# The passage from attention to the experts: the last batch's rows in a freed key stack, one addition on another engine, and unread products on TensorE

## The chip, the cores and the metric

One NeuronCore of a Trainium2 chip runs the whole kernel. The metric is the device time of one execution in microseconds (us); the median of several runs counts. The profile is of one execution of its own, and its times count from the start of its span.

## The reference, cut to what matters

The input x has 8 batches of 512 rows of 256 numbers. A block of attention with adaptive normalization comes first, then a mixture of 16 experts:

```python
h = layernorm(x) * (1 + ca) + sa          # ca, sa, ga, cb, sb, gb: per batch, from silu(c) @ wmod
x = x + ga * attention(h)                 # local windows, plus a gated remote part; ends with out @ w_out
h = layernorm(x) * (1 + cb) + sb
x = x + gb * experts(h)                   # all 4096 rows: logits h @ gate_w.T, one expert a row,
                                          # at most 320 rows an expert, relu(h @ w1) @ w2
```

A row's place in its expert's list is the count of earlier rows with the same expert, so routing is done batch by batch in order, and no expert can start before the last batch has been routed.

## The kernel before

The kernel has two blocks, and all engines meet between them. The first does attention, second norm and routing for one batch after the other; the second goes through the 16 experts.

**First block.** Its order is written out by hand. There are ten steps: "pro", "first" (batch 0), "mid" (batches 1 to 6), "last" (batch 7) and "epi", and each has 17 slots. `SLOT_JOBS` names the jobs of TensorE in each slot; the letter ahead of the point tells whose batch: A projects the next batch (s + 1), C and L do the remote and local part of the present one (s), D finishes the one before (s - 1). Each engine walks through the same slots; `head` functions add what is no job of the ring. So in step "epi" only the D jobs of batch 7 are left: OT (transposes of o, slot 1), WO (the product with w_out, slot 4), H (transposes of the normalized rows h2, slots 10 and 11), LG (logits: 16 instructions of 16 columns, each with an fp32 weight load of 128x128, slot 12), and LOC (counting of the places, slot 15). Results go through a ring of three PSUM banks (`RING`); `S1` and `S2` are four further banks for the scores.

What the other engines do in "epi", in order:

- Slot 0: `add_latent` adds the remote part `rm` to the local part `o`, two of four row tiles on VectorE (j = 0), two on GpSimd (j = 1). SP waits for the store and the scatter of batch 6 (`x1_stored`, `scattered`), then loads x once more into the `x1` columns of the tile `rows` (`xres_in`) and a broadcast of the batch's modulation into `mod_bc` (`modbc_in`). Slot 1: SP loads expert 1's weights into the room of a query stack.
- WO: VectorE multiplies each bank by ga out of `mod_bc` (line L956), adds x (`add_residual`, L443) and gathers the statistics of the norm (`last_stats`); GpSimd computes 1/deviation, VectorE applies it with cb and sb (`last_norm`, L985 and L990). SP stores x1.
- ScalarE copies the banks of OT and H into `d_t`; LG and LOC are read by VectorE (L997 and after, up to `slot_i`, L1030). Then GpSimd scatters the rows of `rows` with four indirect DMAs into `expert_in` (L1249) and waits for them; the block ends.

`rows` is a single tile [128, 4, 515], for all batches: h2, x1 and three columns (ROW_P, ROW_T, ROW_G) in each row. The key stacks `k_st[0]` and `k_st[1]` serve even and odd batches; batch 7 uses the second one, so `k_st[0]` is not read any more once batch 6's scores are done (`s2_full` of batch 6).

**Second block.** SP first loads the rows of expert 0 (`xg`). TensorE transposes them (L1509), ScalarE and VectorE split them and the weights into two parts (`xt_h`, `xt_l`, `w_h`, `w_l`), and then TensorE does 48 products up and 48 down for each expert (L1516), with `h_h`, `h_l` split between them by ScalarE and VectorE. The next expert's weights are loaded and split meanwhile.

Of the kernel before, what the change touches and what calls it, by code (L numbers as in the profile page):

```python
# [13 lines left out]
P = 128  # L14
# [111 lines left out]
def adaln_moe_kernel(nc, x, wq, wk, wv, wgq, wgk, wgv, r_out, gl_w, gr_w, w_out, gate_w, w1, w2, c_in, wmod, out):  # L126
# [11 lines left out]
    with top:  # L138
# [22 lines left out]
        with att:  # L161
# [96 lines left out]
            k_st = [sb(f"k_stack{i}", [KS_ROWS + 3, W + H * S], BF16) for i in range(2)]  # L258
# [39 lines left out]
            h2, x1 = rows[:, :, 0:D], rows[:, :, ROW_X:ROW_X + D]  # L298
            mod_rows = rows[0:B * 4 * KD, 0, 0:P]
            mod_bc = sb("mod_bc", [P, 3, D])  # L300
            turn = sb("turn", [1, 1])
# [40 lines left out]
            ao_ready, x1_ready, x1_stored = sig("attn_out_ready", 2), sig("x1_ready", 2), sig("x1_stored", 1, 16)  # L342
            xres_in, modbc_in = sig("x_again_in", 1, 16), sig("mod_bc_in", 1, 16)
# [102 lines left out]
            def modulate(eng, ns, b):  # L446
                for j in range(2):
                    eng.wait_ge(h2n_ready.sem, h2n_ready.at(b, j + 1))
                    h = h2[:, 2 * j:2 * j + 2, :]
# [4 lines left out]
            with nc.Block() as block:  # L454
# [3 lines left out]
                def _(pe):  # L458
# [119 lines left out]
                    def job_H(job, b, p, j):  # L578
                        pe.wait_ge(h2_ready.sem, h2_ready.at(b, j + 1))
                        pair_tr(job, h2, j)  # L580
# [101 lines left out]

                    def head(kind, s, c, slot):
                        if kind in ("first", "mid", "last"):
# [34 lines left out]
                    prelude()  # L719
                    steps(Run(pe, {"T": job_T, "Q": job_Q, "K": job_K, "GQ": job_GQ, "V": job_V, "GK": job_GK, "GV": job_GV,  # L720
# [129 lines left out]
                def _(dve):  # L850
# [111 lines left out]
                    def second_stats(b):  # L962
                        dve.wait_ge(x1_ready.sem, x1_ready.at(b, 2))
                        norm_stats(dve, x1, b, ln2_chain, var2_ready)

                    def second_norm(b):
                        norm_apply(dve, x1, h2, b, rstd2_ready, h2n_ready, 2)

                    def last_stats(b, j):

                        dve.wait_ge(x1_ready.sem, x1_ready.at(b, j + 1))
                        for t in (2 * j, 2 * j + 1):
                            v.bn_stats(ln_raw[:, t, :], x1[:, t, :]).then_inc(ln2_chain.sem, 1)
# [8 lines left out]
                    def last_norm(b):  # L982

                        for t in range(NT):
                            v.scalar_tensor_tensor(h2[:, t, :], x1[:, t, :], ln_mv[:, t, 0:1], mod_bc[:, 1, :], ALU.subtract, ALU.mult  # L985
                                                   ).then_inc(h2s_ready.sem, 1)
                        dve.wait_ge(rstd2_ready.sem, rstd2_ready.at(b, 1))
                        for t in range(NT):
                            dve.wait_ge(h2s_ready.sem, t + 1)
                            last = v.scalar_tensor_tensor(h2[:, t, :], h2[:, t, :], ln_rs[:, t:t + 1], mod_bc[:, 2, :], ALU.mult, ALU.add)  # L990
# [3 lines left out]
                    def job_LG(job, b, p, j):  # L994
# [17 lines left out]
                        v.reciprocal(rows[:, :, ROW_P], rt[:, 2, :])  # L1012
                        v.tensor_scalar(rows[:, :, ROW_T], rows[:, :, ROW_T], float(S), None, ALU.add)
                        v.tensor_scalar(rows[:, :, ROW_G], rows[:, :, ROW_G], 4.0, None, ALU.add)
# [203 lines left out]
                def _(pool):  # L1218
# [23 lines left out]
                    def job_LOC(job, b, p, j):  # L1242
# [5 lines left out]
                        for t in range(NT):  # L1248
                            g.indirect_dma_start(xs_d, bass.IndirectOffsetOnAxis(slot_i[p][:, t:t + 1], 0), rows[:, t, :], None,  # L1249
                                                 bounds_check=SLOTS - 1, oob_is_err=False).then_inc(scattered.sem, 16)  # L1250
# [56 lines left out]
                def _(sp):  # L1307
# [43 lines left out]
                    def head(kind, s, c, slot):  # L1351
# [29 lines left out]
                        if kind in ("mid", "last", "epi"):  # L1381
                            b, p = s - 1, 1 - c
                            if slot == 0:
# [3 lines left out]
                                sp.dma_start(x1[:, :, :], xv[b]).then_inc(xres_in.sem, 16)  # L1387
# [354 lines left out]
```

## Time and profile before

| | us |
|---|---|
| median of 3 runs | 768.4 (768.17 to 768.66) |
| profiled execution, its own time | 769.4 |
| its span, first to last instruction | 767.7 |
| TensorE busy | 662.1 (86% of the span) |
| VectorE busy | 538.0 (70%) |
| ScalarE busy | 414.2 (54%) |
| GpSimd busy | 346.9 (45%) |
| granted TensorE clock, mean | 0.927 of full |

A busy share is an average over both blocks; what sets the time has to be read from the stretch that the change touches. The first block ends and the second begins near 499.5 us of the span. In the rows, PE is TensorE, PEld its weight loads, DVE VectorE, ACT ScalarE, POOL GpSimd, and SPq the DMA queue of SP; L and a number is a line of the kernel before.

### The profile page before, as it was taken

The numbers are of one execution on the slowest core, as the hardware profiler recorded it, in microseconds if no ns is written. First come the engines' busy times: TensorE is split into PE (matmuls) and PEld (weight loads), VectorE is DVE, ScalarE is ACT, GpSimd is POOL, SyncE is SP. The second block draws the span as 40 slices with busy tenths as digits, with TensorE's granted clock in tenths as the row PEclk, the third lists the DMA queues.
The fourth block names the chain that finished last, engine by engine and source line by source line (L and its number), as shares of the span: only waits on it lengthen the run. The fifth ranks groups of instructions, "written<-read, shape, count | busy, mean of one in ns | idle before, by whom it ended". The sixth has DMA issues, their size and how long they took to land. (4 is left out here: it accounts for less than half of the span.)

```text
span 767.7 us, 22569 instructions
## 1 busy us (share of the span) xinstructions
PE 662.1 (86%) x8943; PEld 575.6 (75%) x8943; DVE 538.0 (70%) x1475; ACT 414.2 (54%) x864; POOL 346.9 (45%) x354
## 2 busy tenths in 40 slices
PE   4676899899899899898998695369999999999995
PEld 3555677677778677686777564269999999999994
DVE  6835487778988889889877364286677756776662
ACT  3304666556766667666665561064556546564550
POOL 3201124334335354343453243224757766677756
PEclk9857899889999999999999778579999999999998
DMA  7751984935435356163361237175676766666411
GB/s 210 204 129 47 232 213 130 277 112 174 138 122 150 93 176 172 60 188 111 129 187 57 88 117 238 56 229 188 214 232 190 237 198 221 208 212 212 144 45 47
DMA packets 99050, 122.56 MB, mean 160 GB/s; under 512 B 8973, under 2 KB 87912, under 8 KB 98962
## 3 DMA queue, kind: packets, MB, share of 16 engines
q1 hardware_dynamic: 79186, 92.88, 41.4%
q0 software_dynamic: 6656, 17.89, 6.3%
q10 hardware_dynamic: 13120, 10.55, 5.2%
q8 instruction: 64, 1.05, 0.6%
q14 instruction: 24, 0.20, 0.1%
HBM read 64.31 MB, written 28.45 MB: 121 GB/s over the span
## 5 line engine op out<-in xcount | busy, mean ns | idle before, releaser
L831 ACT ACTIVATE p_t<-bank 128x512 f32<-128x512 f32 x128 | 76.3, 596 | 92.9 <-PE bank L652 92.7
L1632 DVE SCALAR_TENSOR_TENSOR h_l<-bank,h_h 128x320 fp32r<-128x320 f32 x128 | 62.4, 488 | 72.4 <-ACT h_h L1593 68.7
L1223 POOL TENSOR_TENSOR parts<-rest,parts 128x512 bf16<-128x512 f32 x32 | 37.2, 1164 | 109.3 <-DVE parts L893 109.3
L1035 DVE TENSOR_REDUCE nmx<-bank 128x4 f32<-128x384 f32 x128 | 66.6, 549 | 23.6 <-PE bank L619 23.1
L1516 PE MATMUL bank<-h_h,w_h 128*128 128x320 f32 x256 | 80.5, 314 | 1.9 <-DVE h_l L1632 0.7
L1516 PE MATMUL bank<-xt_h,w_h 128*128 128x320 f32 x256 | 79.9, 312 | 1.5 <-DVE xt_l L1627 1.5
L1516 PE MATMUL bank<-xt_h,w_l 128*128 128x320 f32 x256 | 79.6, 311 | 0.0
L1516 PE MATMUL bank<-xt_l,w_h 128*128 128x320 f32 x256 | 79.6, 311 | 0.0
L1516 PE MATMUL bank<-h_l,w_h 128*128 128x320 f32 x256 | 79.1, 309 | 0.0
L1516 PE MATMUL bank<-h_h,w_l 128*128 128x320 f32 x256 | 79.1, 309 | 0.0
L794 ACT ACTIVATE bank<-mask_k 128x512 f32<-128x512 bf16 x126 | 75.6, 600 | 0.7
L1593 ACT ACTIVATE h_h<-bank 128x320 fp32r<-128x320 f32 x128 | 56.1, 438 | 30.8 <-PE bank L1516 30.8
L615 PE MATMUL bank<-mask_q,ident_b 128*32 128x384 bf16 x512 | 47.4, 360 | 25.5 <-DVE nmx L1035 16.7
L1688 POOL DMA_INDIRECT gb<-mod_rows,gate_row x48 | 59.5, 1240 | 17.7 <-issue 17.4
L652 PE MATMUL bank<-q_stack_or_weights,k_stack 99*128 99x64 bf16 x1024 | 54.0, 198 | 8.1 <-issue 3.5
L1601 ACT ACTIVATE y_t<-bank 128x320 f32<-128x320 f32 x32 | 14.0, 438 | 83.2 <-PE bank L1516 83.2
L652 PEld LDWEIGHTS bank<-q_stack_or_weights,k_stack 99*128 99x128 bf16 x1024 | 41.0, 101 | 20.8 <-issue 6.0
L1693 POOL DMA_INDIRECT out_rows<-y_s,token x48 | 47.4, 988 | 18.6 <-issue 18.6
L1235 POOL TENSOR_TENSOR sr<-sr,rstat 128x128 f32<-128x128 f32 (+3 forms) x32 | 23.1, 723 | 67.2 <-DVE rstat L929 67.2
L1516 PEld LDWEIGHTS bank<-h_h,w_h 128*128 128x128 f32 x256 | 48.0, 188 | 5.5 <-issue 5.5
L619 PEld LDWEIGHTS bank<-k_stack,q_stack_or_weights 96*32 96x32 bf16 x2048 | 40.8, 102 | 13.4 <-issue 6.8
L1516 PEld LDWEIGHTS bank<-xt_h,w_h 128*128 128x128 f32 x256 | 48.6, 190 | 1.9 <-DVE xt_l L1627 1.9
(240 smaller groups left out, 1905.7 us busy)
## 6 DMA issues: line engine op xcount, KB each, us to landing
q_stack_or_weights<-in_L_ffn_w SPq DMA_DIRECT2D x32, 1024.0 KB, 7.4
q_stack_or_weights<-parts SPq DMA_DIRECT2D x96, 128.0 KB
k_stack<-parts SPq DMA_DIRECT2D x96, 128.0 KB
expert_in<-zero ACTq DMA_DIRECT2D x20, 515.0 KB
residual<-expert_in SPq DMA_DIRECT2D x16, 259.0 KB
xin<-in_L_attn_x SPq DMA_DIRECT2D x8, 512.0 KB, 6.1
rows<-in_L_attn_x SPq DMA_DIRECT2D x8, 512.0 KB, 3.6
out_rows<-rows SPq DMA_DIRECT2D x8, 512.0 KB, 4.0
```

The lines of the kernel that those rows point to most:

```text
L615: mm(r[QB * a:QB * a + QB, 0:NT * SEEN], ident_b[:, QB * a:QB * a + QB], mask_q[:, :, :], start=True, stop=False, skip_group_check=True)
L619: last = mm(r[QB * a:QB * a + QB, t * SEEN:(t + 1) * SEEN], q_st[p][0:KS_ROWS, h, w * QB:(w + 1) * QB], k_st[p][0:KS_ROWS, h * S + w * QB: ...
L652: last = mm(r[:, w * W:(w + 1) * W], k_st[p][:, h * S + w * W:h * S + w * W + 2 * W], q_st[p][:, h, w * W:(w + 1) * W], start=False, stop= ...
L794: nc.scalar.activation(S2[h % 2][:, :], mask_k[:, :, :], ACT.Copy).then_inc(s2_masked.sem, 1)
L831: nc.scalar.activation(p_t[slot % NPT][:, :], S2[slot % 2][:, :], ACT.Exp).then_inc(exp_ready.sem, 1)
L1035: v.tensor_reduce(nmx[:, :, h], S1[n % 2][:, 0:NT * SEEN].rearrange("p (t j) -> p t j", t=NT), AX_X, ALU.max, negate=True).then_inc(s1_fre ...
L1223: g.tensor_tensor(parts[m][:, 2, :], rest[m % 2][:, :], parts[m][:, 1, :], ALU.subtract).then_inc(p3_ready.sem, 1)
L1516: last = mm(dst, l, r, start=(n == 0), stop=(n == len(terms) - 1))
L1593: nc.scalar.activation(h_h[:, m, :], UP[m % NU][:, 0:CAP], ACT.Relu).then_inc(hh_ready.sem, 1)
L1632: v.scalar_tensor_tensor(h_l[:, m, :], UP[m % NU][:, 0:CAP], 0.0, h_h[:, m, :].bitcast(F32), ALU.max, ALU.subtract).then_inc(h_split.sem, 1)
L1688: g.indirect_dma_start(gb[p][0:n, i, :], None, mod_d.rearrange("b r d -> (b r) d"), bass.IndirectOffsetOnAxis(gate_row[p][0:n, i:i + 1], 0 ...
L1693: g.indirect_dma_start(out.rearrange("b s d -> (b s) d"), bass.IndirectOffsetOnAxis(token[p][0:SR[i], i:i + 1], 0), y_s[p][0:SR[i], i, :], ...
```

## The change

The last batch gets rows and modulation of its own: both lie in the first key stack, whose tile grows from 99 to 128 partitions (`last_rows`, `last_mod_bc`); `rows_of_batch`, `h2_of`, `x1_of` and `mod_of` choose between them and the old tiles. SP issues their two loads in slot 2 of step "last", after a wait for batch 6's last scores, and no load in slot 0 of "epi". ROW_P, ROW_T and ROW_G of the last batch are written into the new rows, and the scatter, the store and the norm take them from there. In "epi" VectorE does both additions of `add_latent`, GpSimd none. TensorE issues products that nobody reads: in "epi" 8, 22, 5 and 34 products of 128x512 bf16 in slots 0, 7, 13 and 16 (into a bank of the scores), and 8 fp32 products of 128x128 at the start of the second block. Nothing is left out of the computation. The core of the diff:

```diff
-            k_st = [sb(f"k_stack{i}", [KS_ROWS + 3, W + H * S], BF16) for i in range(2)]
+            k_s = [sb("k_stack0_or_last_rows", [P, W + H * S], BF16), sb("k_stack1", [P, W + H * S], BF16)]
+            k_st = [s_[0:KS_ROWS + 3, :] for s_ in k_s]
...
-            h2, x1 = rows[:, :, 0:D], rows[:, :, ROW_X:ROW_X + D]
+            last_rows = k_s[0][:, 0:2 * NT * ROW].bitcast(F32).rearrange("p (t c) -> p t c", t=NT)
...
+            last_mod_bc = k_s[0][:, 2 * NT * ROW:2 * NT * ROW + 2 * 3 * D].bitcast(F32).rearrange("p (r d) -> p r d", r=3)
+
+            def rows_of_batch(b):
+                return last_rows if b == B - 1 else rows
...
             def add_residual(eng, ns, b, j):
                 eng.wait_ge(ao_ready.sem, ao_ready.at(b, j + 1))
-                eng.wait_ge(xres_in.sem, xres_in.at(b, 1))
+                if b == B - 1:
+                    eng.wait_ge(last_x_in, 16)
+                else:
+                    eng.wait_ge(xres_in.sem, xres_in.at(b, 1))
...
+                    def keep_busy(n):
+
+                        for _ in range(n):
+                            mm(S1[0][:, :], ident_b[:, :], mask_k[:, :, :], start=True, stop=True)
+
                     def head(kind, s, c, slot):
+                        if kind == "epi" and slot in IDLE:
+                            keep_busy(IDLE[slot])
...
                     prelude()
+                    IDLE = {0: 8, 7: 22, 13: 5, 16: 34}
...
                     def job_WO(job, b, p, j):
                         r = full(job)
-                        dve.wait_ge(modbc_in.sem, modbc_in.at(b, 1))
-                        if not is0(b):
-                            dve.wait_ge(scattered.sem, scattered.at(b - 1, NT))
-                        v.tensor_tensor(h2[:, 2 * j:2 * j + 2, :], r[:, :].rearrange("p (t d) -> p t d", t=2),
-                                        bc(mod_bc[:, 0:1, :], [P, 2, D]), ALU.mult).then_inc(ao_ready.sem, 1)
+                        if b == B - 1:
+                            dve.wait_ge(last_mod_in, 16)
+                        else:
+                            dve.wait_ge(modbc_in.sem, modbc_in.at(b, 1))
+                            if not is0(b):
+                                dve.wait_ge(scattered.sem, scattered.at(b - 1, NT))
+                        v.tensor_tensor(h2_of(b)[:, 2 * j:2 * j + 2, :], r[:, :].rearrange("p (t d) -> p t d", t=2),
+                                        bc(mod_of(b)[:, 0:1, :], [P, 2, D]), ALU.mult).then_inc(ao_ready.sem, 1)
...
                         if slot == 0 and kind in ("mid", "last", "epi"):
                             add_latent(dve, v, s - 1, 0)
+                            if kind == "epi":
+                                add_latent(dve, v, s - 1, 1)
...
-                        if slot == 0 and kind in ("mid", "last", "epi"):
+                        if slot == 0 and kind in ("mid", "last"):
                             add_latent(pool, g, s - 1, 1)
...
-                            if slot == 0:
+                            if slot == 2 and kind == "last":
+                                sp.wait_ge(s2_full.sem, s2_full.at(b, H))
+                                sp.dma_start(x1_of(B - 1), xv[B - 1]).then_inc(last_x_in, 16)
+                                sp.dma_start(last_mod_bc, mod_d[B - 1, 0:3, :].unsqueeze(0).to_broadcast([P, 3, D])).then_inc(last_mod_in, 16)
+                            if slot == 0 and kind != "epi":
                                 if not is0(b):
                                     sp.wait_ge(x1_stored.sem, x1_stored.at(b - 1, 1))
                                     sp.wait_ge(scattered.sem, scattered.at(b - 1, NT))
-                                sp.dma_start(x1[:, :, :], xv[b]).then_inc(xres_in.sem, 16)
+                                sp.dma_start(x1_of(b), xv[b]).then_inc(xres_in.sem, 16)
...
+                    for _ in range(8):
+                        mm(YA[0][:, 0:P], ident[:, :], ident[:, :], start=True, stop=True)
                     transpose_rows(0, 0, 0)
                     expert_steps(pe, run)
```

## Rows read from the trace of the kernel before

**Rows 1.** Chain that ended last, in order of time: start us, us, what.
```profile
499.53 0.38 SPq L1461
...
502.62 1.55 PE bank L1509 x6
...
505.61 7.75 PE bank L1516 x42
...
515.62 14.32 PE bank L1516 x96
...
530.59 0.66 PE bank L1509 x6
```

**Rows 2.** Timeline of VectorE, 455 to 500: start us, us, instruction [idle before <-releaser].
```profile
465.32 0.69 DVE L436 TENSOR_TENSOR o<-o,pr_t 128x512 f32<-128x512 f32 x1
473.77 0.69 DVE L956 TENSOR_TENSOR rows<-bank,mod_bc 128x512 f32<-128x512 f32 x1 [7.76 <-DMA mod_bc<-mod_rows]
...
487.50 0.23 DVE L997 TENSOR_REDUCE rt<-bank 128x4 f32<-128x64 f32 x1 [5.62 <-PE bank L587]
```

**Rows 3.** Timelines of GpSimd and of SP's queue in the same stretch.
```profile
465.78 1.35 POOL L436 TENSOR_TENSOR o<-o,pr_t 128x512 f32<-128x512 f32 x1
...
495.47 0.97 POOL L1249 DMA_INDIRECT expert_in<-rows,slot_i  x1 [0.30 <-issue]
...
468.15 0.51 SPq L1390 DMA_DIRECT2D mod_bc<-mod_rows  x1
```

**Rows 4.** Timeline of TensorE from the last local transposes to LOC.
```profile
463.57 0.60 PE L469 MATMUL bank<-ident,pv_s 128*128 128x128 f32 x4
467.18 1.62 PE L469 MATMUL bank<-ident,o 128*128 128x128 f32 x8 [3.02 <-POOL o L436]
468.73 4.81 PE L574 MATMUL bank<-wout_s,d_t 128*128 128x256 f32 x16
481.15 1.97 PE L469 MATMUL bank<-ident,rows 128*128 128x128 f32 x8 [7.60 <-DVE rows L990]
483.89 3.57 PE L587 MATMUL bank<-gate_t,d_t 128*128 128x16 f32 x16 [0.78 <-ACT d_t L780]
489.13 0.21 PE L594 MATMUL bank<-onehots_behind_zeros,tri 128*128 128x64 bf16 x1 [1.67 <-DVE onehots_behind_zeros L1005]
...
489.31 0.24 PE L597 MATMUL bank<-seen,ones_b 128*128 128x64 bf16 x1
...
471.22 0.59 PE L574 MATMUL bank<-wout_s,d_t 128*128 128x256 f32 x2
...
472.30 0.59 PE L574 MATMUL bank<-wout_s,d_t 128*128 128x256 f32 x2
```

**Rows 5.** Windows: stretch, engines' busy us (instructions), granted clock, DMA share, GB/s.
```profile
464.00:466.00 2.00, 0.17 (x2) 0.00 (x0) 1.90 (x5) 0.00 (x0) 1.68 (x3) 1.00 0.56 216
...
468.00:470.00 2.00, 2.00 (x7) 1.52 (x6) 0.00 (x0) 1.18 (x2) 0.00 (x0) 0.50 0.56 135
...
478.00:480.00 2.00, 0.00 (x0) 0.00 (x0) 1.92 (x11) 0.00 (x0) 1.20 (x1) 0.50 0.87 304
...
508.00:510.00 2.00, 2.00 (x14) 2.00 (x13) 1.69 (x4) 1.15 (x4) 0.00 (x0) 0.86 0.96 377
```

**Rows 6.** The same view, in step "last".
```profile
426.00:428.00 2.00, 1.10 (x5) 1.10 (x6) 0.00 (x0) 0.00 (x0) 0.85 (x1) 0.50 1.05 388
428.00:430.00 2.00, 2.00 (x33) 1.36 (x31) 0.32 (x1) 1.69 (x3) 0.00 (x0) 0.50 0.11 42
```

**Rows 7.** Timeline of TensorE near the kernel's start: mask product, and the next.
```profile
62.56 0.39 PE L648 MATMUL bank<-mask_k,ident_b 128*128 128x512 bf16 x1
62.79 0.40 PE L652 MATMUL bank<-q_stack_or_weights,k_stack 99*128 99x64 bf16 x8
```

**Rows 8.** Timeline of all engines at the experts' start: VectorE's rows.
```profile
505.51 2.50 DVE L1622 TENSOR_TENSOR w_l<-q_stack_or_weights,w_h 128x512 fp32r<-128x512 f32 x4
...
508.09 0.49 DVE L1632 SCALAR_TENSOR_TENSOR h_l<-bank,h_h 128x320 fp32r<-128x320 f32 x1
```

More of the change, by code:

```diff
@@ L297, in adaln_moe_kernel, with h2_of, x1_of, mod_of @@
             rows = sb("rows", [P, NT, ROW])
-            h2, x1 = rows[:, :, 0:D], rows[:, :, ROW_X:ROW_X + D]
+            last_rows = k_s[0][:, 0:2 * NT * ROW].bitcast(F32).rearrange("p (t c) -> p t c", t=NT)
             mod_rows = rows[0:B * 4 * KD, 0, 0:P]
             mod_bc = sb("mod_bc", [P, 3, D])
+            last_mod_bc = k_s[0][:, 2 * NT * ROW:2 * NT * ROW + 2 * 3 * D].bitcast(F32).rearrange("p (r d) -> p r d", r=3)
+            def rows_of_batch(b):
+                return last_rows if b == B - 1 else rows
+            def h2_of(b):
+                return rows_of_batch(b)[:, :, 0:D]
+            def x1_of(b):
+                return rows_of_batch(b)[:, :, ROW_X:ROW_X + D]
+            def mod_of(b):
+                return last_mod_bc if b == B - 1 else mod_bc
             turn = sb("turn", [1, 1])
@@ L342, in adaln_moe_kernel @@
             ao_ready, x1_ready, x1_stored = sig("attn_out_ready", 2), sig("x1_ready", 2), sig("x1_stored", 1, 16)
+            last_x_in, last_mod_in = sem("last_x_in"), sem("last_mod_in")
             xres_in, modbc_in = sig("x_again_in", 1, 16), sig("mod_bc_in", 1, 16)
@@ L579, in job_H @@
                         pe.wait_ge(h2_ready.sem, h2_ready.at(b, j + 1))
-                        pair_tr(job, h2, j)
+                        pair_tr(job, h2_of(b), j)
                     def job_LG(job, b, p, j):
@@ L963, in second_stats @@
                         dve.wait_ge(x1_ready.sem, x1_ready.at(b, 2))
-                        norm_stats(dve, x1, b, ln2_chain, var2_ready)
+                        norm_stats(dve, x1_of(b), b, ln2_chain, var2_ready)
                     def second_norm(b):
-                        norm_apply(dve, x1, h2, b, rstd2_ready, h2n_ready, 2)
+                        norm_apply(dve, x1_of(b), h2_of(b), b, rstd2_ready, h2n_ready, 2)
                     def last_stats(b, j):
@@ L984, in last_norm @@
                         for t in range(NT):
-                            v.scalar_tensor_tensor(h2[:, t, :], x1[:, t, :], ln_mv[:, t, 0:1], mod_bc[:, 1, :], ALU.subtract, ALU.mult
+                            v.scalar_tensor_tensor(h2_of(b)[:, t, :], x1_of(b)[:, t, :], ln_mv[:, t, 0:1], mod_of(b)[:, 1, :], ALU.subtract, ALU.mult
                                                    ).then_inc(h2s_ready.sem, 1)
@@ L989, in last_norm @@
                             dve.wait_ge(h2s_ready.sem, t + 1)
-                            last = v.scalar_tensor_tensor(h2[:, t, :], h2[:, t, :], ln_rs[:, t:t + 1], mod_bc[:, 2, :], ALU.mult, ALU.add)
+                            last = v.scalar_tensor_tensor(h2_of(b)[:, t, :], h2_of(b)[:, t, :], ln_rs[:, t:t + 1], mod_of(b)[:, 2, :], ALU.mult, ALU.add)
                             if t % 2:
@@ L1010, in job_LG @@
                         chained(v.tensor_reduce(rt[:, 2, :], lge[:, :, :], AX_X, ALU.add), route_chain, b, 5)
-                        v.reciprocal(rows[:, :, ROW_P], rt[:, 2, :])
-                        v.tensor_scalar(rows[:, :, ROW_T], rows[:, :, ROW_T], float(S), None, ALU.add)
-                        v.tensor_scalar(rows[:, :, ROW_G], rows[:, :, ROW_G], 4.0, None, ALU.add)
+                        to = rows_of_batch(b)
+                        v.reciprocal(to[:, :, ROW_P], rt[:, 2, :])
+                        v.tensor_scalar(to[:, :, ROW_T], rows[:, :, ROW_T], float(S), None, ALU.add)
+                        v.tensor_scalar(to[:, :, ROW_G], rows[:, :, ROW_G], 4.0, None, ALU.add)
                     def job_LOC(job, b, p, j):
@@ L1248, in job_LOC @@
                         for t in range(NT):
-                            g.indirect_dma_start(xs_d, bass.IndirectOffsetOnAxis(slot_i[p][:, t:t + 1], 0), rows[:, t, :], None,
+                            g.indirect_dma_start(xs_d, bass.IndirectOffsetOnAxis(slot_i[p][:, t:t + 1], 0), rows_of_batch(b)[:, t, :], None,
                                                  bounds_check=SLOTS - 1, oob_is_err=False).then_inc(scattered.sem, 16)
```

7 lines of the change are left out of this document (4 added, 3 removed).

## The prediction, made before the changed kernel was run

> **What bounds the kernel now.** I read the chain of waits in order of time first. From the block change at 499.53 us to the end it is TensorE's expert products: 96 in 14.32 us, then six transposes in 0.66 us, and so on at 15.7 us an expert [rows 1]. Nothing else stands in that chain once the first expert's second half begins at 515.62, so the change, which alters nothing behind the first transposes, can only move the start of that row of products. What lies ahead of it is the passage: the last batch's attention output, norm, routing and scatter, where the engines work one after the other.
>
> The timelines of the passage, one engine at a time, give its chain. VectorE ends the local part and adds half of o at 465.32 [rows 2]; GpSimd adds the other half from 465.78 for 1.35 us, to 467.13 [rows 3]; TensorE turns o at 467.18 and multiplies by w_out from 468.73, 16 instructions [rows 4]; VectorE's first product with the gate begins at 473.77, and its 7.76 us of idle time end with the arrival of mod_bc, which SP issued only at 468.15 [rows 2, 3]. Then come VectorE's norm to 481.15, TensorE's H and LG to 487.50, VectorE's routing, GpSimd's scatter, whose last issue is over at 496.44, and its landing and the block change, 499.53 [rows 1 to 4].
>
> Last I read the granted clock by stretches: 1.00 at 464 to 466, 0.50 at 468 to 470, 0.50 again at 478 to 480 and still so until within 508 to 510 [rows 5]; between, WO's products came at full pitch from 471.22 [rows 4]. These are the levels 2.4 and 1.2 GHz. So part of WO, all of H and LG, and the first expert's start run at half clock. The first fall follows 3 us in which TensorE did nothing, 464.17 to 467.18, the second the idle time behind WO's end at 473.54 [rows 4].
>
> **The change, part by part.**
>
> *o by VectorE alone.* A second add of 0.69 us behind the first, 465.32 + 2 x 0.69 = 466.70, against GpSimd's 467.13 [rows 2, 3]. GpSimd issued scatters until 465.77 and so could not start earlier; VectorE had nothing else to do until 473.77, so the moved add delays nothing. Gain 0.4 us.
>
> *x and modulation of the last batch early.* The two loads leave the place behind the scatter of batch 6 and go to slot 2 of the step before, about 425.5 us, some 45 us before they are read. What is behind them on SP: the maxima of the second half (slot 4) and batch 6's store. They queue behind batch 6's own two loads; 0.9 MB at the 388 GB/s of 426 to 428 is 2.3 us, and the DMA engines stood at 0.11 of their time in 428 to 430 [rows 6]. Cost nothing there; without that cover at most these 2.3 us on batch 6's WO. On SP the loads of expert 1's weights, issued behind mod_bc before, now come some 10 us earlier, beside batch 6's scatter; nobody waits for either before the experts. What is late next is WO itself. Its products had a pitch of 0.216 us at full clock (471.22 to 472.30, five of them) [rows 4]; the last of 16 began 0.37 before the end at 473.54, so the eighth at 473.17 - 8 x 0.216 = 471.44, and WO0 was there at about 471.85. VectorE could have begun 1.9 us earlier than it did: 473.77 - 471.85. Gain 1.9 us.
>
> *8 unread products before o is turned.* A 128x512 bf16 product of mask_k with ident_b, the same as these, stands in the trace at full clock: 0.23 us to the next [rows 7]. Eight take 1.9 us, from 464.1 to 466.0, ahead of 466.70: they delay nothing. If the clock holds through OT, WO's first eight take 8 x 0.217 = 1.74 us in place of 2.92 (468.73 to the ninth's start, 471.66): 1.2 us. If it falls as before, nothing. I take 1.2, since before the clock was full when these products are to begin [rows 5].
>
> So VectorE begins WO at 473.77 - 0.4 - 1.9 - 1.2 = 470.25. From there to H its work is the same 7.4 us (473.77 to 481.15) [rows 2, 4]: H starts at 477.65.
>
> *22 unread products behind WO.* WO ends at 468.2 + 16 x 0.217 = 471.7, and 22 x 0.23 = 5.1 us fills to 476.8, under 477.65. At half clock they would take 10 us and H would wait for them; the clock is full when they begin, and they are dense.
>
> *H and LG at full clock.* From H to LG took 2.74 us (481.15 to 483.89), LG to VectorE's read 3.61 (to 487.50) [rows 2, 4]. LG's pitch is 3.57/16 = 0.22 at half clock; six transposes, each with such an fp32 weight load too, take 0.66 at full against 1.55 [rows 1], so 0.11 a load: LG saves 16 x 0.11 = 1.75. H to LG saves 0.45 (four transposes of 0.22, now 0.11, less the wait for the second pair of rows). Upper end 2.2 us. But from 476.8 to LG's end there are 4.9 us of transposes and 16-column products only, and in the trace before just these two kinds, 481.15 to 487.46, ran on at 0.50 without raising the clock [rows 4, 5]. Whether they hold a full clock no row says. Lower end 0; I take 1.7, a fall shortly before LG's end.
>
> The Trainium skill (TensorE: Matmul & The Clock Gate, Part 4: PE-mode transpose) says that transposes do not count as busy for the clock as other products do. By that rule H would not hold the clock, and the gain here would be the lower end; the trace agrees in that H at 481.15 did not raise it.
>
> *5 before LOC.* 5 x 0.23 = 1.2 us against the 1.67 us that TensorE waits there [rows 4]: nothing at full clock, 0.6 us late at half (2.3 us). LOC itself is behind VectorE's own work: nothing.
>
> *34 behind LOC, 8 fp32 at the experts' start.* From LOC's end, 489.55, to the block change are 9.9 us; 34 x 0.23 = 7.8 us fits; half of them at half clock, 11.7, would not, by 1.8. The eight are 16 instructions of 0.11 = 1.8 us from the block change, and the transposes wait 3.1 us for xg (499.53 to 502.62): nothing at full, 0.4 us late at half (3.5). What they buy: transposes 0.9 us shorter, and the first expert products at 0.15 (14.32/96) in place of twice that. VectorE holds part of it back: its split of w2 (505.51, 2.5 us) must end before the first h_l at 508.09 [rows 8]. Shifted 0.9 earlier with the transposes, h_l begins at 507.2 and product group m=3 at 507.7, behind it; five groups of six and some tenths of waiting end at 512.5, where the 48th product ended at 514.2 before (42 of them by 513.36) [rows 1]. Gain 1.75 us, if the clock is full when the first expert's products begin; 0.9 if it falls during xg's wait and transposes.
>
> **Sum.** 0.4 + 1.9 + 1.2 + 1.7 + 1.75 = 6.95 us, say 7.0. Routing, scatter, its landing and the tail keep their lengths; every later expert starts earlier by the same. The profiled execution has 769.4 us (span 767.7, 1.7 around it), so 762.4; the median of the runs is 1.0 lower, 768.4: **761.4 us**.
>
> **Rivals.** *Experts start at half clock.* The idle time between the 34 products and xg lets it fall. For it: nothing but transposes stands in the 3.4 us between the eight products and the expert's first, and before, 3 us of idling and some transposes were followed by a fall [rows 4, 5]. Against it: the 34 products end only some 2 us before the eight, so the engine comes from dense work. Passage 5.2 + 0.9, less up to 0.9 where the first products wait on the slow transposes: 762.3 to 763.2.
>
> *Clock lost after WO.* Full through WO, then H and LG at half, LOC 0.6 late; the 34 raise it again. 3.5 - 0.6 + 1.3 = 4.2 us: 764.2. For it: 4.9 us of transposes and 16-column products in a row. Against it: the 22 products end only 0.9 us before H. (The Trainium skill's rule on transposes, above, would make this the case.)
>
> *Slower: the unread products are themselves the path.* Place: TensorE's queue ahead of H, LOC and the block change. Slack 5.8 (WO's end to H) + 1.6 + 9.9 = 17.3 us against 22 + 5 + 34 = 61 products. At 0.46 (half clock throughout) they take 28 us, H comes 4 us late and the block change 10 behind the new plan, 8 behind the old: about 777. It decides where the lateness passes the 2.3 us that the loads and o give: 61 p = 19.6, p = 0.32, that is with full clock in less than some 60% of their time. Against it: WO, begun at half clock at 468.73, was at full pitch by 471.22 [rows 4].
>
> *Nothing moves.* mod_bc's wait would have to be covered by another transfer; no other one is awaited before 499.53. Least likely.
>
> **How the numbers follow.** The forecast with its own range 760.2 to 762.3 gets 0.5; experts at half clock 0.22; clock lost after WO 0.18; slower 0.05; nothing 0.03; the last 0.02 is more gain than 8.2 us. 0.2% is 1.5 us, about what a measurement tells from no change: faster 0.92, same 0.03, slower 0.05. The range reaches from full clock everywhere (7.5 us and 1.0 for shorter landings) to the clock lost after WO: 759.8 to 764.4.
>
> **What would show it.** VectorE's L956 work released by TensorE and not by a DMA, starting some 3.5 us earlier; a clock of 1.00 from 461 to the end of WO, and at LG; TensorE's last unread product over before LOC's inputs and before the block change; block change near 494.3; the first expert's second half at 508.6 to 509 in place of 515.62, and 15.7 us an expert behind. The prediction is wrong if H or LOC is released by TensorE's own queue, if the block change waits for the 34, or if the clock stands at 0.50 in LG and the first expert.

## The result, and the profile after

The changed kernel takes **762.68 us** (median of 20 runs, 758.62 to 770.80) against 768.81 us before (20 runs, 766.43 to 773.93) on the same chip: ratio **0.9923**, 95% interval 0.9898 to 0.9948, which is 4.0 to 7.8 us less. The forecast of 761.4 us is 1.3 us under the median, and its range, 759.8 to 764.4, holds it. The interval also holds the gain of the forecast's full case (7.0 us) and those of its two nearest rivals (5.2 to 6.1, and 4.2), so the time alone doesn't tell which of them happened; the stretches below do. Two further comparisons of the same kernel with the one before gave 0.9902 [0.9869, 0.9936] and 0.9900 [0.9863, 0.9936].

The profiled execution of the changed kernel took 770.8 us, the slowest of the 20 and 8 us over their median, though its passage was shorter than before. So its time says nothing; its stretches do. I cut the passage in two: from VectorE's first add to o of the last batch to the block change, and from there to the second half of the first expert (where the row of 96 products begins in the chain). Behind that, 252.1 us remain to the end of the span, before (252.08) and after (252.13) alike.

| us | first stretch | second stretch | sum |
|---|---|---|---|
| before | 34.21 | 16.09 | 50.30 |
| changed, first profile | 30.49 | 15.24 | 45.73 |
| changed, second profile (e1) | 28.24 | 15.87 | 44.11 |
| changed, third profile (e10) | 28.40 | 15.75 | 44.15 |

The passage gives 4.57, 6.19 and 6.15 us in three executions. The rest of a profiled time is the moment at which the passage begins: VectorE's first add stands at 465.32 us before [rows 2], and at 471.24, 459.17 and 467.02 us in the three. For the third, 467.02 - 465.32 - 6.15 = -4.45 us; its 764.96 us against 769.4 are -4.4.

The steps of the passage, in us; "first products" are those of the first expert from the first to the last ahead of the second half, with the wait for the hidden rows behind them:

| step | before | first profile | e1 | e10 |
|---|---|---|---|---|
| first add to o, to VectorE's WO | 8.45 | 4.78 | 4.79 | 4.78 |
| WO to H | 7.38 | 7.38 | 7.37 | 7.38 |
| H to LG | 2.74 | 2.23 | 2.23 | 2.23 |
| LG to VectorE's read of it | 3.61 | 3.60 | 1.97 | 1.97 |
| routing, to the slots | 3.07 | 3.38 | 3.07 | 3.07 |
| scatter, to the block change | 8.96 | 9.12 | 8.81 | 8.97 |
| block change to xg's transposes | 3.09 | 3.62 | 3.55 | 3.47 |
| transposes to the first product | 2.99 | 2.58 | 2.32 | 2.32 |
| first products | 10.01 | 9.04 | 10.00 | 9.96 |

VectorE's timeline of the changed kernel, first profile (start us, us, instruction, and in brackets the idle time before it and what ended it), answers to [rows 2]:

```profile
471.24 1.29 DVE L452 TENSOR_TENSOR o<-o,pr_t 128x512 f32<-128x512 f32 x2
...
476.02 0.69 DVE L987 TENSOR_TENSOR k_stack_or_last_rows<-bank,k_stack_or_last_rows 128x512 f32<-128x512 f32 x1 [3.49 <-PE bank L594]
...
489.23 0.22 DVE L1028 TENSOR_REDUCE rt<-bank 128x4 f32<-128x64 f32 x1 [5.09 <-PE bank L607]
```

Both adds are VectorE's, WO is released by TensorE and no longer by mod_bc's arrival, and it begins 4.78 us behind the first add where it was 8.45. TensorE's timeline of the same execution answers to [rows 4]; L706 are the unread products, L1598 the eight fp32 ones:

```profile
469.92 1.89 PE L706 MATMUL bank<-mask_k,ident_b 128*128 128x512 bf16 x8
472.59 1.09 PE L489 MATMUL bank<-ident,o 128*128 128x128 f32 x8 [0.78 <-DVE o L452]
474.02 3.69 PE L594 MATMUL bank<-wout_s,d_t 128*128 128x256 f32 x16 [0.34 <-ACT d_t L808]
477.55 4.91 PE L706 MATMUL bank<-mask_k,ident_b 128*128 128x512 bf16 x22
483.40 1.45 PE L489 MATMUL bank<-ident,k_stack_or_last_rows 128*128 128x128 f32 x8 [0.94 <-DVE k_stack_or_last_rows L1021]
485.63 3.56 PE L607 MATMUL bank<-gate_t,d_t 128*128 128x16 f32 x16 [0.78 <-ACT d_t L808]
489.03 2.29 PE L706 MATMUL bank<-mask_k,ident_b 128*128 128x512 bf16 x5
491.12 0.26 PE L614 MATMUL bank<-onehots_behind_zeros,tri 128*128 128x64 bf16 x1
491.40 7.92 PE L706 MATMUL bank<-mask_k,ident_b 128*128 128x512 bf16 x34
...
501.76 3.08 PE L1598 MATMUL bank<-ident 128*128 128x128 f32 x16 [2.43 <-PEq L474]
```

The same in e10, from LG on, where the clock fell later:

```profile
481.41 1.93 PE L607 MATMUL bank<-gate_t,d_t 128*128 128x16 f32 x16 [0.78 <-ACT d_t L808]
483.19 1.96 PE L706 MATMUL bank<-mask_k,ident_b 128*128 128x512 bf16 x5
485.25 8.35 PE L706 MATMUL bank<-mask_k,ident_b 128*128 128x512 bf16 x34
495.44 2.02 PE L1598 MATMUL bank<-ident 128*128 128x128 f32 x16 [1.84 <-PEq L474]
498.89 0.88 PE L1547 MATMUL bank<-ident,xg 128*128 128x128 f32 x6 [1.42 <-DMA xg<-expert_in]
501.21 0.64 PE L1554 MATMUL bank<-xt_h,w_h 128*128 128x320 f32 x1 [1.45 <-DVE xt_l L1667]
```

LG's 16 products took 1.93 us there against 3.56 in the first profile and before [rows 4]; the expert's first product, 0.64 us, is at half clock. The granted clock, first of the first profile, then of e10 (stretch, length, busy us of PE, PEld, DVE, ACT, POOL with instructions, clock, DMA share, GB/s):

```profile
474.00:476.00 2.00, 1.98 (x9) 1.79 (x10) 0.00 (x0) 0.36 (x1) 0.00 (x0) 1.00 0.92 360
...
484.00:486.00 2.00, 1.08 (x7) 0.82 (x7) 0.14 (x1) 1.20 (x2) 0.00 (x0) 0.86 0.00 0
486.00:488.00 2.00, 2.00 (x11) 2.00 (x11) 0.00 (x0) 0.00 (x0) 0.00 (x0) 0.50 0.00 0
...
502.00:504.00 2.00, 2.00 (x14) 2.00 (x14) 1.97 (x5) 1.93 (x4) 0.00 (x0) 0.62 0.53 139
...
506.00:508.00 2.00, 0.55 (x6) 0.31 (x4) 1.02 (x3) 1.49 (x4) 0.00 (x0) 1.00 0.91 278
```

```profile
480.00:482.00 2.00, 1.22 (x10) 1.01 (x10) 0.00 (x0) 1.07 (x2) 0.00 (x0) 1.00 0.00 0
482.00:484.00 2.00, 2.00 (x15) 1.53 (x16) 0.55 (x3) 0.10 (x1) 0.00 (x0) 0.89 0.00 0
484.00:486.00 2.00, 2.00 (x10) 0.69 (x9) 1.75 (x11) 0.15 (x1) 0.00 (x0) 0.50 0.00 0
...
498.00:500.00 2.00, 0.88 (x6) 0.64 (x6) 0.59 (x1) 0.20 (x1) 0.00 (x0) 1.00 0.76 195
500.00:502.00 2.00, 0.79 (x3) 0.79 (x4) 1.73 (x4) 2.00 (x5) 0.00 (x0) 0.66 0.93 274
502.00:504.00 2.00, 2.00 (x9) 2.00 (x8) 1.92 (x4) 1.42 (x4) 0.00 (x0) 0.50 0.89 268
```

WO is at full clock in both, where it was at 0.50 at its start before [rows 5]. Behind H's transposes the clock falls once: in the first profile just ahead of LG (0.86 at 484 to 486), in e10 right behind it (0.89 at 482 to 484). And it falls once more at the experts' start: while the eight products run in the first profile (0.62 at 502 to 504, then full for the expert), behind them in e10 (0.66, then 0.50 for the expert).

In e10's chain (start us, us, what), which answers to [rows 1], the expert's first 42 products take what they took before, 7.70 against 7.75:

```profile
495.84 3.01 DMA xg<-expert_in
498.85 0.04 issue
498.89 0.89 PE bank L1547 x6
...
501.21 7.70 PE bank L1554 x42
...
511.17 14.31 PE bank L1554 x96
```

### The profile page after: what moved, and what is told of

Same layout as the page of the kernel before. It is cut to its first block and busy times, and to the rows that moved or that the text cites. A ratio compares the mean times of both kernels' runs of the same rounds, so it can differ in the third digit from the quotient of the medians.

```text
span 769.1 us, 22738 instructions
## 1 busy us (share of the span) xinstructions
PE 677.1 (88%) x9028; PEld 581.8 (76%) x9028; DVE 537.3 (70%) x1476; ACT 414.0 (54%) x864; POOL 345.3 (45%) x353
## 5 line engine op out<-in xcount | busy, mean ns | idle before, releaser
L635 PEld LDWEIGHTS bank<-mask_q,ident_b 128*32 128x32 bf16 x512 | 13.9, 97 | 45.3 <-DVE nmx L1067 27.0
L1554 PEld LDWEIGHTS bank<-h_h,w_l 128*128 128x128 f32 x256 | 48.1, 188 | 0.0
L1554 PEld LDWEIGHTS bank<-xt_h,w_l 128*128 128x128 f32 x256 | 48.1, 188 | 0.0
```

The costliest lines, as they stand in the source:

```text
L635: mm(r[QB * a:QB * a + QB, 0:NT * SEEN], ident_b[:, QB * a:QB * a + QB], mask_q[:, :, :], start=True, stop=False, skip_group_check=True)
L1554: last = mm(dst, l, r, start=(n == 0), stop=(n == len(terms) - 1))
```

## The experiments

The theory: the loads and the unread products each give a part (some 2.3 and 4 us), the products by the clock alone. Its rivals: one of them does all of it; the products give nothing but delay; and, for what was missed, the clock lost in LG and at the experts' start is worth 1.3 to 3.1 us more. The first four kernels ran on one chip (before: 769.64 us), the next four on another occasion (772.57), the last four on a third (773.76); each ratio is against its own.

**The changed kernel again** (e1, and e10 in the third group), unaltered.

> The changed kernel once more. The passage is measured from VectorE's first addition to o of the last batch to the block change (34.2 us in the trace of before, 30.5 in the first trace of the changed kernel), and then from the block change to the first expert's second half (16.1 and 15.2). If the gain lies in these two stretches, as I hold, both come out again within 1.5 us whatever the rest of the execution does, and the time is some 4 to 7 us below before. Rival: the 50 us steps of the attention ahead of it moved; then the stretches are unchanged in length and the difference stands before them.

> The changed kernel a third time, beside the filled one on the same chip. If its gaps let the clock fall now in one place and now in another, the two stretches together lie between 43.9 and 45.8 us, and either LG takes 3.6 us, or the first expert starts at half clock (10 us from its first product to its second half), or both. Rival: the first trace was the exception, and both run at full clock, 43 us or less.

Measured: 762.69 us, ratio 0.9902 [0.9869, 0.9936], and 765.30 us, 0.9900 [0.9863, 0.9936]. The sums are 44.11 and 44.15, and the time is the 4 to 7 us lower that I expected, or a little more. The first stretch, 28.24 us in e1, is 2.25 under the first profile's 30.49, where I had expected 1.5 at most: LG ran at half clock there and at full here. e6 and e12 below have the same instructions up to the block change; they show LG to its read at 2.02 and 2.05 us, so LG at half clock is one execution of five.

**The loads and o, no products** (e2).

```diff
-                    IDLE = {0: 8, 7: 22, 13: 5, 16: 34}
+                    IDLE = {}
...
-                    for _ in range(8):
-                        mm(YA[0][:, 0:P], ident[:, :], ident[:, :], start=True, stop=True)
```

> Early loads and o on VectorE, none of the unread products. My theory: only the waits go, 1.9 us of mod_bc and 0.4 us of o; first stretch 31.9 us, second 16.1 as before, total 2.3 us under before, and LG at half clock. Rival, the loads are the whole gain: total 5 to 6 us under before. Rival, products are the whole gain: no difference to before.

Measured: 768.13 us, ratio 0.9969 [0.9939, 0.9999], 2.4 us. The timelines of TensorE and, last row, of VectorE:

```profile
466.70 1.09 PE L489 MATMUL bank<-ident,o 128*128 128x128 f32 x8 [2.50 <-DVE o L452]
468.14 5.22 PE L594 MATMUL bank<-wout_s,d_t 128*128 128x256 f32 x16 [0.34 <-ACT d_t L808]
...
471.67 0.69 DVE L987 TENSOR_TENSOR k_stack_or_last_rows<-bank,k_stack_or_last_rows 128x512 f32<-128x512 f32 x1 [5.02 <-PE bank L594]
```

From o's transposes to VectorE's WO are 4.97 us (6.59 before): the loads are worth 1.62. What releases it is TensorE, whose WO begins at half clock (5.22 us against 3.69 for the 16). H and LG are as long as before, 2.75 and 3.61. The first stretch is 31.98 us, as expected (31.9); the second is 17.15 where I had expected the 16.09 of before, so the sum, 49.13, is only 1.2 under before. That second stretch is weighed in the account of the prediction. e9, with o on VectorE and the old loads, takes 2.53 us longer from the first add to WO (8.84 against 6.31): what the loads give also moves from execution to execution.

**The products alone** (e3): the kernel before with `keep_busy`, `IDLE` and the eight, the loads and o left as they were.

```diff
+                        if kind == "epi" and slot in IDLE:
+                            keep_busy(IDLE[slot])
...
+                    IDLE = {0: 8, 7: 22, 13: 5, 16: 34}
...
+                    for _ in range(8):
+                        mm(YA[0][:, 0:P], ident[:, :], ident[:, :], start=True, stop=True)
```

> The unread products alone, in the kernel before. My theory: WO's start still waits for mod_bc, so the products there buy nothing; H to LG 0.5 us and the first expert 0.9 us remain: first stretch 33.7, second 15.2, total 1.4 us under before. Rival, the clock is the whole gain: first stretch 30.5 and 5 us under before. Rival, the products stand in the way: slower than before.

Measured: 768.53 us, ratio 1.0002 [0.9973, 1.0031]: nothing, from 69 unread products and the eight. WO on TensorE is at full clock (3.69 us), but VectorE still waits for the transfer:

```profile
470.14 0.69 DVE L964 TENSOR_TENSOR rows<-bank,mod_bc 128x512 f32<-128x512 f32 x1 [7.69 <-DMA mod_bc<-mod_rows]
```

The first add to WO takes 8.38 us (8.45 before). The 22 products then end 4.01 us ahead of H, and H and LG run at half clock (2.69 and 3.61). Its second stretch is 15.78 us, the sum 50.07. I had expected 1.4 us: H to LG gave 0.05 in place of 0.5, as the products had ended too early, and the second stretch 0.3 in place of 0.9. So the two halves of the change together give more (5.9 to 7.7 us) than apart (2.4 and 0): through WO the clock pays only where the wait for the transfer is gone, and the count of 22 fits only the earlier H.

**LG's gaps filled** (e4): three products more behind WO, one between H's two groups of transposes, three between H and LG.

```diff
-                    IDLE = {0: 8, 7: 22, 13: 5, 16: 34}
+                    IDLE = {0: 8, 7: 25, 11: 1, 12: 3, 13: 5, 16: 34}
```

> The changed kernel with 25 unread products in place of 22 behind WO, and 1 ahead of the second half of H and 3 ahead of LG, so that the gaps between H and LG are filled. If the clock fell there only because transposes and gaps stood in a row, LG runs at full clock: its 3.6 us become 1.9, the first stretch is 28.8 us and the total 1.7 us under the changed kernel. Rival: LG's own 16-column products lose the clock whatever stands ahead, and nothing changes. Rival: the added products delay H or LG, 0.2 us each, slower than the changed kernel.

Measured: 763.82 us, ratio 0.9917 [0.9881, 0.9953]. The clock is 1.00 from WO to LOC, LG to its read 1.96 us; the sum is 43.57, 0.5 under e1 and e10, which had LG at full clock too (the first products are at full clock here, 9.02 us). Behind the passage this execution takes some 1 us more than all others (253.1 against 252.0 to 252.4), so nothing is left of that. I had expected 1.7 us under the changed kernel. No difference in time that these runs can tell.

**Every gap filled** (e5, and e11 in the third group): e4's edit, with 6 products ahead of LOC and 40 behind, 12 fp32 ones at the experts' start and six more behind xg's transposes.

```diff
-                    IDLE = {0: 8, 7: 22, 13: 5, 16: 34}
+                    IDLE = {0: 8, 7: 25, 11: 1, 12: 3, 13: 6, 16: 40}
...
-                    for _ in range(8):
+                    for _ in range(12):
...
                     transpose_rows(0, 0, 0)
+                    for _ in range(6):
+                        mm(YA[0][:, 0:P], ident[:, :], ident[:, :], start=True, stop=True)
```

> The changed kernel with every gap of TensorE filled: 8, 25, 1, 3, 6 and 40 unread products in slots 0, 7, 11, 12, 13 and 16, and at the experts' start 12 fp32 ones ahead of the transposes and 6 behind them. If what is left is the clock (mine): 1.00 from WO to the first expert, first stretch 28.4 us, second 14.5, together 42.9 against 50.3 of before, total 7 to 8 us under before. Rival: more products only stand in the way (40 end after the block change, or 12 make the transposes late): second stretch 15.5 or more. Rival: the first expert is held by VectorE's and ScalarE's splits, clock or not: second stretch 15.2.

> The filled kernel again. If filling every gap takes the chance out of it: LG 1.97 us, first product to second half 9.03, both stretches together 42.6 within 0.3, clock 1.00 throughout; the time 1 to 3 us under the changed kernel beside it. Rival: its first trace was luck, and the stretches come out like the changed kernel's; no difference in time.

Measured: 765.92 us, 0.9907 [0.9875, 0.9939], and 765.25 us, 0.9909 [0.9878, 0.9940]. In e11, by stage, LG, block change to transposes, transposes to first product, and first products:

```profile
483.10:485.06 1.96, 1.96 (x17) 1.87 (x18) 0.00 (x0) 0.00 (x0) 0.00 (x0) 1.00 0.00 0
...
497.05:500.16 3.11, 2.92 (x25) 2.76 (x25) 2.98 (x6) 2.19 (x4) 0.00 (x0) 1.00 0.54 121
500.16:502.48 2.32, 2.21 (x19) 2.02 (x19) 1.01 (x4) 1.41 (x4) 0.00 (x0) 1.00 0.83 218
502.48:511.51 9.03, 8.30 (x54) 7.74 (x55) 8.64 (x21) 7.55 (x17) 2.73 (x3) 1.00 1.01 321
```

The clock is 1.00 in each, and the sums are 42.63 and 42.81: 7.7 and 7.5 us under before, 1.3 us and more under every trace of the changed kernel. That is the full gain which the forecast summed to 6.95. But the time on the same chip is the changed kernel's, 765.25 against 765.30 us. What the trace shows inside the passage, the times don't confirm; a gain of some 1.5 us is below what they tell apart.

**Without the eight fp32 products** (e6).

```diff
-                    for _ in range(8):
-                        mm(YA[0][:, 0:P], ident[:, :], ident[:, :], start=True, stop=True)
```

> The changed kernel without the 8 fp32 products at the experts' start. If they hold the clock for the first expert, it is at half in the first expert's first products and the second stretch is 16.1 us or more, as in the kernels without products; if they only delay the arrival of xg or the transposes, it is under the 15.2 to 15.9 of the changed kernel, and xg lands in 2.6 us in place of 3.1.

Measured: one run, 765.83 us. By windows and by the stage of the first products, the expert begins at half clock and stays there longer than in any profile of the changed kernel (10.97 us of first products against 9.04 to 10.00):

```profile
498.00:501.00 3.00, 1.54 (x6) 1.14 (x6) 1.03 (x4) 1.40 (x4) 0.00 (x0) 0.50 0.79 243
...
501.02:511.99 10.97, 10.24 (x54) 10.02 (x55) 9.09 (x21) 7.70 (x17) 2.58 (x3) 0.77 0.78 250
```

The second stretch is 17.05 us against 15.24 to 15.87 with the eight: they are worth 1.2 to 1.8 us, and the rival by which they only delay falls.

**Products doubled** (e7).

```diff
-                    IDLE = {0: 8, 7: 22, 13: 5, 16: 34}
+                    IDLE = {0: 16, 7: 44, 13: 10, 16: 68}
...
-                    for _ in range(8):
+                    for _ in range(16):
```

> Every count of unread products doubled: 16, 44, 10, 68 and 16. At full clock (0.233 us each) the first 16 end 1.1 us behind o, the 44 end 4.4 us behind H's inputs, the 10 0.7 us late for LOC, and the 68 5.9 us behind the block change of now; LG gains 1.6 where it was at half clock. First stretch 28.3 + 12.1 = 40.4 us, with VectorE's wait ahead of routing longer and TensorE without idle time; total 4 us over before. Rival: they run beside the real work at no cost, total as the changed kernel. Rival: the clock falls under so much work: 0.46 each, first stretch over 55.

Measured: 775.20 us, ratio 1.0023 [0.9989, 1.0057], 7.7 to 9.5 us over the changed kernel by the ratios (1.0023 against 0.9900 to 0.9923, of 772.57). TensorE's timeline:

```profile
472.60 9.66 PE L706 MATMUL bank<-mask_k,ident_b 128*128 128x512 bf16 x44
482.09 1.04 PE L489 MATMUL bank<-ident,k_stack_or_last_rows 128*128 128x128 f32 x8
...
488.04 14.84 PE L706 MATMUL bank<-mask_k,ident_b 128*128 128x512 bf16 x68
503.18 3.81 PE L1598 MATMUL bank<-ident 128*128 128x128 f32 x32 [0.30 <-PEq L474]
```

H follows the 44 products without a wait (WO to H 11.02 us against 7.38), and the block change follows the 68 (13.93 us behind the slots against 8.97). The sum is 54.16, 3.9 over before. This is the slower rival's mechanism, but with 122 products, not 61, and at full clock: 44 in 9.66 are 0.22 us each. I had expected 40.4 us for the first stretch; it is 37.59. The place was right and the size too large: a product took 0.22 us where I had put 0.233, so each group ended less late than expected (the 44 made H 3.64 us late and not 4.4, the 68 the block change 4.96 and not 5.9), and H to LG is 0.36 us shorter than in e10.

**The loads alone** (e8): e2 with the second half of o back on GpSimd.

```diff
-                            if kind == "epi":
-                                add_latent(dve, v, s - 1, 1)
...
-                        if slot == 0 and kind in ("mid", "last"):
+                        if slot == 0 and kind in ("mid", "last", "epi"):
```

> The early loads alone: o half on GpSimd as before, no unread products. My theory: the wait for mod_bc goes and WO itself comes last, 1.9 us earlier: from the first addition to WO 6.5 to 6.8 us in place of 8.45. Rival: the loads are worth all of the 3.7 us that WO gained: 4.8.

Measured: one run, 771.10 us; first add to WO 7.87 us, where I had expected 6.5 to 6.8. The miss is in o, not in the loads (o's transposes to WO 4.98 us). GpSimd's timeline, and TensorE's last:

```profile
466.69 1.32 POOL L1281 DMA_INDIRECT expert_in<-rows,slot_i  x1 [0.30 <-issue]
468.02 1.29 POOL L452 TENSOR_TENSOR o<-o,pr_t 128x512 f32<-128x512 f32 x1
...
469.36 1.09 PE L489 MATMUL bank<-ident,o 128*128 128x128 f32 x8 [4.04 <-POOL o L452]
```

GpSimd's add waits for batch 6's last scatter and begins 1.55 us behind VectorE's first, at 466.47, against 0.46 before [rows 2, 3]. So the moved add is worth 0.5 us in the execution profiled before and 1.5 in this one: it also takes o off GpSimd's queue.

**o alone** (e9): the kernel before with both additions on VectorE.

```diff
+                            if kind == "epi":
+                                add_latent(dve, v, s - 1, 1)
...
-                        if slot == 0 and kind in ("mid", "last", "epi"):
+                        if slot == 0 and kind in ("mid", "last"):
```

> The kernel before with both additions to o on VectorE, nothing else. My theory: mod_bc still comes last, and its load is issued when batch 6's scatter has landed, so WO starts where it did, 8.4 us behind the first addition, though TensorE turns o 0.4 us earlier. Rival: the addition is on the path by itself, and WO starts 0.4 to 0.5 us earlier, 8.0.

Measured: one run, 777.80 us; the sum is 52.23. TensorE, SP's queue and VectorE:

```profile
472.98 1.09 PE L469 MATMUL bank<-ident,o 128*128 128x128 f32 x8 [2.50 <-DVE o L436]
...
474.78 0.51 SPq L1392 DMA_DIRECT2D mod_bc<-mod_rows  x1
...
480.47 0.69 DVE L956 TENSOR_TENSOR rows<-bank,mod_bc 128x512 f32<-128x512 f32 x1 [7.55 <-DMA mod_bc<-mod_rows]
```

o is turned 1.35 us behind the first add, as in the changed kernel, and it buys nothing: mod_bc, issued behind the scatter, still ends the wait. The first add to WO is 8.84 us.

**The experts' start filled alone** (e12): the changed kernel with e5's fp32 products, `IDLE` untouched.

```diff
-                    for _ in range(8):
+                    for _ in range(12):
...
                     transpose_rows(0, 0, 0)
+                    for _ in range(6):
+                        mm(YA[0][:, 0:P], ident[:, :], ident[:, :], start=True, stop=True)
```

> The changed kernel with 12 fp32 products ahead of the first transposes and 6 behind them in place of the 8, all else as it is. If what the clock lacks there is work between the transposes and the first expert's product: 9.0 us from that product to the second half, second stretch 14.4 to 14.6. Rival: the fall comes from the idle time ahead of the block change, behind the 34; then the 12 run at half clock, 5 us, the transposes come 2 us late, and the second stretch is over 16.

Measured: one run, 765.94 us; second stretch 15.70. TensorE, and the window of most of the twelve:

```profile
496.50 4.54 PE L1598 MATMUL bank<-ident 128*128 128x128 f32 x24 [2.42 <-PEq L474]
500.88 0.82 PE L1547 MATMUL bank<-ident,xg 128*128 128x128 f32 x6
501.54 1.50 PE L1601 MATMUL bank<-ident 128*128 128x128 f32 x12
503.15 0.41 PE L1554 MATMUL bank<-xt_h,w_h 128*128 128x320 f32 x1
```

```profile
497.50:500.50 3.00, 3.00 (x16) 3.00 (x16) 2.14 (x4) 1.17 (x3) 0.00 (x0) 0.50 0.82 225
```

The first products now run at full clock (0.41 us, 9.02 in all, against 0.64 and 9.96 in e10). But TensorE had idled for 2.42 us ahead of the twelve. The granted clock was 1.00 until 497.25, fell 0.75 us into them and was at 0.50 until some 500.7, so they took 4.54 us in place of e11's 2.92, and the transposes stand 4.41 us behind the block change (3.11 in e11). The second stretch of 15.70 is neither the 14.4 to 14.6 of my theory nor the rival's 16 and more: the theory has the first products right, the rival the twelve. So the fill at the experts' start isn't enough by itself. e5 and e11, with more products ahead of the block change too, kept the clock; which of those were needed was not tried one by one.

## Why the prediction was right, and where it was not

- **What bounds the kernel: right.** All of the gain lies ahead of the first expert's second half; behind it are 252.1 us before and after, and an expert still takes 15.7 us. The absolute times that the prediction gave as signs (block change near 494.3) came in no profile of the changed kernel (501.73, 487.41, 495.42), as the passage began at another moment in each.
- **o, 0.4 us: right in this execution** (0.51: the first add to o's transposes 1.86 to 1.35 us). "GpSimd issued scatters until 465.77" was read rightly, but that this end moves from run to run was not weighed (1.5 us in e8).
- **The loads, 1.9 us: right**, 1.62 in e2 against before (2.53 against e9). The release by TensorE and not by mod_bc is there in every kernel with early loads, and absent in e3 and e9.
- **The clock through WO, 1.2 us: right**, 1.54 (4.97 in e2 to 3.43 from o's transposes to WO). With these three WO begins 3.67 us earlier; the forecast had 3.5.
- **The eight ahead of o and the 22: right.** They ended ahead of o and of H in all three (0.78 and 0.94 us of idle time).
- **H and LG, 1.7 us: the size was low by 0.4 us in four of five executions and too high in the fifth.** H to LG gave 0.51 in each. LG gave 1.64 in e1 and e10, 1.59 and 1.56 in e6 and e12, where the clock fell shortly before LG's end as the 1.7 supposed, and 0 in the first profile. The doubt was put in the right place ("Whether they hold a full clock no row says"), and the answer is that it hangs on the execution. The prediction weighed the Trainium skill (TensorE: Matmul & The Clock Gate, Part 4: PE-mode transpose), by which transposes don't count as busy as other products do; H's transposes ran to their end at full clock, and the fall behind them, ahead of LG or behind it, doesn't tell whether it was they or the gaps around them.
- **The 5 and the 34: right.** LOC was 0.31 us late where all of the 5 ran at half clock (the first profile, e6 and e12: 2.3 us for the 5) and not late in e1 and e10; the block change never waited for the 34.
- **The first expert, 1.75 us: wrong, and the step that failed.** "Gain 1.75 us, if the clock is full when the first expert's products begin; 0.9 if it falls during xg's wait and transposes." It was full there only in the first profile, where it had fallen earlier; in e1 and e10 it fell in those very 3 us. The gain on the second stretch was 0.85, 0.22 and 0.34 us. The 0.9 of the lower case was too much as well: the transposes to the first product gave 0.67, but xg's transposes came 0.4 to 0.5 us later behind the block change than before, and the first 42 products took 7.70 us against 7.75. e5 and e11 show that the condition was rightly put: with the clock held, the second stretch gives 1.73 and 1.63 us.

That is the rival "experts start at half clock", which had 0.22 against 0.5 for the forecast's own case. In e10 the terms ahead of it come to 3.67 + 0.51 + 1.64 - 0.01 = 5.81, with 0.34 from the expert 6.15; the forecast had 5.2 + 1.75. The rival's 762.3 to 763.2 us holds the median of 762.68. The likeliest case, full clock throughout, occurred in none of the three profiled executions of the changed kernel. So that 761.4 lies only 1.3 us from the median is in part luck: the terms up to WO were right, H and LG gave a little more than forecast, and that made up for some of what the expert's term lacked. The rival "clock lost after WO" is the first profile in part: LG at half, but the expert's products at full, 4.57 us. The slower rival's condition, 0.32 us a product, was not reached: the 61 took 15.1 to 15.2 us in all, 0.25 each, the 5 and part of the 34 at half clock among them. That nothing moves is excluded by WO's new releaser and by the ratio.

One figure makes the expert's term smaller than the eight are worth. The second stretch before was 16.09 us, but 17.05 to 17.49 in the four kernels without fp32 products ahead of the expert (e2, e6, e8, e9). Against those the eight give 1.2 to 2.3 us. The profile before was a short one there, and a forecast from one execution can't see that.

## What to carry to other kernels

Unread products ahead of a wait buy nothing as long as something else ends that wait, and their count belongs to the new timing: in the old one the same products gave no time that the runs could tell (1.0002). To hold the clock, fill every gap up to the work that is to run fast, the one behind the last fill too: in e12, where a fill ended 2.42 us ahead of the next, most of the next ran at half clock. A forecast that rests on one execution should ask of each term whether it hangs on where a clock's fall or a queue's end happened to lie, and give such a term a range of its own.

## What the runs showed of the hardware that was not expected

- The clock's fall is not tied to the work alone. The same instructions, LG's 16 products behind the same transposes and gaps, took 1.93 us in e10, 1.99 and 2.02 in e6 and e12, and 3.56 in the first profile. A few products in the gaps (seven more in e4) held the clock at 1.00 in each of the three profiles that had them (e4, e5, e11). At the experts' start the clock fell while the fp32 products ran in the three executions with 2.42 to 2.83 us of idle time ahead of them (first profile, e12, e4), and stayed at 1.00 through them in the five with 1.36 to 1.84 us (e5, e11, e3, e1, e10). No run changes that idle time alone, so that it decides is not shown.
- Most of the spread of a kernel's times (758.6 to 770.8 us) arises ahead of the passage: VectorE's first add to the last batch's o stands between 459.17 and 471.6 us in kernels that are alike up to there but for the early loads. Of the 13.7 us between the first profile and e1 (770.8 and 757.13), 12.1 lie there. The last step of the attention ahead of it alone takes 44.75 us before, 44.77 in e4 and 47.60 in e10. The early loads don't set that: e4 has them, e9 without them has 46.24. In the long ones TensorE is longer at half clock behind its wait of some 4 us for GpSimd's half of o: the mean granted clock of the step is 0.81 before and in e4, 0.75 in e10. But that step isn't the whole: in e1, where the passage begins earliest, it takes 47.66. Where the rest arises is open, and to fill that wait too was not tried.
- xg's transposes come 3.0 to 3.1 us behind the block change without the eight products, 3.1 to 3.6 with them, 5.22 with 16 (e7, where they still wait for xg), yet 3.00 and 3.11 with 12 (e5, e11). What delays the transfer is open.
